# Moving the prologue's roots, key/value weights and casts between engines, and reordering its first loads

### Which function is being tuned?

```python
def layer_norm(x, gamma):
    mu = jnp.mean(x, axis=-1, keepdims=True)
    var = jnp.mean(jnp.square(x - mu), axis=-1, keepdims=True)
    return (x - mu) / jnp.sqrt(var + EPS) * gamma
xn = layer_norm(x, gamma)            # x itself comes out of a layer norm
ctx = layer_norm(context, ctx_gamma)
q = (xn @ Wq).reshape(b, n, heads, dim_head).transpose(0, 2, 1, 3) * scale
kv = ctx @ Wkv
k, v = (kv[..., :dim_head], kv[..., dim_head:])
sim = jnp.einsum('bhid,bjd->bhij', q, k)
sim = jnp.where((mask == 0)[:, None, None, :], -jnp.inf, sim)
attn = jax.nn.softmax(sim, axis=-1)
out = jnp.einsum('bhij,bjd->bhid', attn, v)
...
x = x + _L0_xattn_ref(_layernorm(x, axis=-1), ctx_1024, mask_BxS2_ik0, ...)
x = x + _L0_attn_ref(_layernorm(x, axis=-1), ...)
x = x + _L0_ffn_ref(_layernorm(x, axis=-1), ...)
x = x + _L1_xattn_ref(_layernorm(x, axis=-1), ctx_1024, ...)
x = x + _L1_attn_ref(_layernorm(x, axis=-1), ...)
x = x + _L1_ffn_ref(_layernorm(x, axis=-1), ...)
```

### What does the change do?

GpSimd computes the roots of `x` and of the first four context tiles with one `pow` each, and scales and splits the key/value weights. The high parts of the two query weight blocks come from casting DMAs on GpSimd's queue instead of ScalarE copies. The sum behind the flag moves to ScalarE, and only the tail of the mask is prepared ahead of the branch. Four instead of eight context tiles get their statistics ahead of the branch, and the second root group is computed among the later query steps. Engines no longer wait for all constants at their start. The other half of `x` and the second weight block are loaded once the first weight block has landed; the small bias and scale columns are loaded after the attention's loads. There are 14 idle matmuls instead of 28. In the diff a line of dots stands for small hunks left out (new semaphores and constants, dropped waits at the start, the waits for the key/value weights, the issue of the first casting DMA, the moved head mask and column loads).

```diff
...
@@ -563,9 +569,9 @@
             return {"t": ("ctx_lo", n + 1), "m": ("mask_copied", n + 1), "k": ("k_lo", n + 1), "v": ("v_lo", n + 1),
                     "o": ("ot_lo", n + 1)}[kind]
-        STAT_GROUPS = ((0, 2), (2, 4), (4, 6), (6, 9), (9, 12), (12, 16))
+        STAT_GROUPS = ((0, 1), (1, 2), (2, 4), (4, 6), (6, 9), (9, 12), (12, 16))
         group_of = {b: q for q, (b0, b1) in enumerate(STAT_GROUPS) for b in range(b0, b1)}
-        newton_at = {1: 2, 3: 3, 6: 4, 9: 5}
+        newton_at = {1: 3, 3: 4, 6: 5, 9: 6}
         EARLY = 4 * TAIL_TILES
         stats_in = {0: (0, 8), 1: (1, 7), 2: (1, 7), 3: (2, 6), 4: (2, 6), 5: (2, 6), 6: (1, 6), 7: (1, 6), 8: (1, 7)}
         assert EARLY + sum(j1 - j0 for j0, j1 in stats_in.values()) == TAIL_TILES * B
...
@@ -706,23 +712,24 @@
                     pe.wait_ge(z_lo, HT * (hf + 1))
                 if n >= 4:
                     pe.wait_ge(q_lo, n - 3)
-                if n == 3:
-                    x_wait(pe, "shared_free", 1)
                 product(psum[:, n % 4], [(cut(w_of(("q", i)), lambda x: x[:, k, m * P:(m + 1) * P]),
                                           cut(yT, lambda x: x[:, k, hf * 512:(hf + 1) * 512])) for k in range(KC)])\
                     .then_inc(q_ready, 1)
-            idle_products(psum[:, 0, :], 16)
+            idle_products(psum[:, 0, :], 8)
             for t in range(HT):
                 turn_z(t)
-            idle_products(psum[:, 0, :], 12)
+            idle_products(psum[:, 0, :], 6)
             for n in range(8):
                 query(n)
-                if n == 0:
+                if n == 1:
+                    pe.wait_ge(const_ready, CONSTS)
                     pe.wait_ge(flag_part, 1)
                     pe.matmul(FLAG, ones[0:B, :], small[0:B, 152:153], start=True, stop=True).then_inc(XN["shared_ready"], 1)
-                if 3 <= n < 7:
-                    turn_z(n + 1)
+                if n == 5:
+                    x_wait(pe, "shared_free", 1)
+                if 2 <= n < 6:
+                    turn_z(n + 2)
             def attend(nkt):
                 v = xmap(nkt)
...
@@ -997,6 +1005,7 @@
                 for n in range(8, 16):
                     query(n)
                 pe.wait_ge(q_lo, 16)
+                pe.wait_ge(kv_ready, 1)
                 attend(FULL_TILES)
             with pe.If(head_rows_used < 1):
                 attend_short()
...
@@ -1509,19 +1512,20 @@
                 ins.then_inc(q_hi, 1)
             scaled(0)
-            weight_hi(0)
             for t in range(1, HT):
                 scaled(t)
                 turned_z(t - 1)
             turned_z(HT - 1)
+            act.wait_ge(mask_loaded, 16)
+            act.activation(mask_f[0:B, 0:SCTX - TAIL], mask_i[0:B, 0:SCTX - TAIL], ACT.Square, accum_out=small[0:B, 152:153])\
+                .then_inc(flag_part, 1)
+            act.wait_ge(const_ready, CONSTS)
             for n in range(8):
                 query(n)
-                if n == 0:
-                    weight_hi(1)
-                if 3 <= n < 7:
-                    turned_z(n + 1)
                 if 2 <= n < 6:
-                    scaled(n + 2)
+                    turned_z(n + 2)
+                if 1 <= n < 5:
+                    scaled(n + 3)
             def attend(nkt):
                 v = xmap(nkt)
...
@@ -2082,8 +2082,7 @@
                 settle(dve)
                 for u in range(HT):
                     ins = dve.bn_aggr(mvs[h][:, u, :], stats[:, u, :])
-                c.link(ins)
-                yield from rstd_in_steps(c, HT, mvs[h], nws[h], True)
+                ins.then_inc(z_moments, 1)
             def centred(t):
                 dve.scalar_tensor_tensor(out=z[:, t], in0=X[:, t], scalar=mvs[t // HT][:, t % HT, 0:1], in1=gamma_row,
@@ -2094,27 +2093,16 @@
                 dve.wait_ge(z_hi, t + 1)
                 dve.tensor_tensor(yT[1][:, :, sl], quad(psum[:, 4 + t % HT]), yT[0][:, :, sl], ALU.subtract).then_inc(z_lo, 1)
-            def first_masks(c):
-                head = SCTX - HEAD_ROWS
+            head = SCTX - HEAD_ROWS
+
+            def tail_mask():
                 dve.wait_ge(mask_loaded, 16)
-                c.link(dve.memset(maskadd[0:B, SCTX:KEYS], MASKED))
-                c.link(dve.tensor_scalar(maskadd[0:B, 0:head], mask_i[0:B, HEAD_ROWS:SCTX], 0.0, MASKED, ALU.is_equal, ALU.mult))
-                c.link(dve.tensor_scalar(maskadd[0:B, head:SCTX], mask_i[0:B, 0:HEAD_ROWS], 0.0, MASKED, ALU.is_equal, ALU.mult))
-                c.link(dve.tensor_scalar(mask_f[0:B, 0:SCTX - TAIL], mask_i[0:B, 0:SCTX - TAIL], 0.0, None, ALU.not_equal))
-                dve.tensor_reduce(small[0:B, 152:153], mask_f[0:B, 0:SCTX - TAIL], AX.X, ALU.max).then_inc(flag_part, 1)
-
-            def kv_weights(c):
-                dve.wait_ge(wkv_loaded, 32)
-                for k in range(KC):
-                    ins = dve.tensor_scalar(wkv_f[:, k], wkv_f[:, k], cols[:, C_CGAMMA + k:C_CGAMMA + k + 1], None, ALU.mult)
-                c.link(ins)
-                for i in range(2):
-                    ins = dve.tensor_copy(wk[0][:, :, i * XD:(i + 1) * XD], wkv_f[:, :, 0:XD])
-                c.link(dve.tensor_copy(wv[0], wkv_f[:, :, XD:2 * XD]))
-                for i in range(2):
-                    sl = slice(i * XD, (i + 1) * XD)
-                    dve.tensor_tensor(wk[1][:, :, sl], wkv_f[:, :, 0:XD], wk[0][:, :, sl], ALU.subtract)
-                c.link(dve.tensor_tensor(wv[1], wkv_f[:, :, XD:2 * XD], wv[0], ALU.subtract))
+                dve.tensor_scalar(maskadd[0:B, head - TAIL:head], mask_i[0:B, SCTX - TAIL:SCTX], 0.0, MASKED, ALU.is_equal, ALU.mult)
+
+            def head_mask():
+                dve.memset(maskadd[0:B, SCTX:KEYS], MASKED)
+                dve.tensor_scalar(maskadd[0:B, 0:head - TAIL], mask_i[0:B, HEAD_ROWS:SCTX - TAIL], 0.0, MASKED, ALU.is_equal, ALU.mult)
+                dve.tensor_scalar(maskadd[0:B, head:SCTX], mask_i[0:B, 0:HEAD_ROWS], 0.0, MASKED, ALU.is_equal, ALU.mult)
             def query(n):
                 hf, i, m = n // 8, n // 4 % 2, n % 4
@@ -2159,7 +2147,10 @@
                     dve.wait_ge(stat_used, t + 1)
                     for u in range(4):
                         ins = dve.bn_aggr(tail["mv"][0:R, t - 3 + u, :], stats[0:R, u, :])
-                    later(ins)
+                    if t == TAIL_TILES - 1:
+                        ins.then_inc(tail_moments, 1)
+                    else:
+                        later(ins)
             def inverse_roots(q):
                 t0, t1 = (4 * b for b in STAT_GROUPS[q])
@@ -2192,33 +2183,28 @@
             c = piece()
             run(z_norms(c, 0))
             dve.wait_ge(gamma_loaded, 16)
+            dve.wait_ge(z_moments, 1)
             for t in range(HT):
                 centred(t)
-            first_masks(c)
             for t in range(HT):
                 low(t)
-            second = z_norms(c, 1)
+            dve.wait_ge(const_ready, CONSTS)
+            run(z_norms(c, 1))
+            tail_mask()
+            dve.wait_ge(z_moments, 2)
             for n in range(8):
-                if n < 3:
-                    some(second, 3 if n == 2 else 1)
-                if 2 <= n < 6:
-                    centred(n + 2)
-                if 4 <= n < 8:
-                    low(n)
-                if n == 1:
+                if 1 <= n < 5:
+                    centred(n + 3)
+                if 3 <= n < 7:
+                    low(n + 1)
+                query(n)
+                if n == 2:
                     x_wait(dve, "shared_ready", 1)
                     dve.tensor_scalar(flag[:], FLAG, 0.5, None, ALU.is_gt).then_inc(XN["shared_free"], 1)
                     x_wait(dve, "shared_free", 1)
                     finished(flag_ready)
-                if n == 7:
-                    kv_weights(c)
-                query(n)
                 if n >= 4:
                     tile_stats()
-                    tile_stats()
-            run(inverse_roots(0))
-            dve.wait_ge(cols_loaded, 16 * 8)
-            c.link(dve.tensor_scalar(cols[:, C_OMR:C_OMR + 8], cols[:, C_MUR:C_MUR + 8], -1.0, 1.0, ALU.mult, ALU.add))
             close(c)
             def attend(nkt):
@@ -2404,6 +2390,8 @@
                     later(ins)
                 for n in range(8, 16):
                     tile_stats()
+                    if n < 12:
+                        tile_stats()
                     if n == 12:
                         ctx_low(0, 0)
                         ctx_low(0, 1)
@@ -2412,10 +2400,12 @@
                         ctx_low(0, 3)
                     if n == 14:
                         keys_low(0)
+                    if n == 11:
+                        run(inverse_roots(1))
                     query(n)
                 values_low(0)
                 maximum(0)
-                roots = inverse_roots(1)
+                roots = inverse_roots(2)
                 some(roots, 4)
                 maximum(1)
                 ctx_low(1, 0)
...
```

(106 more changed lines are left out.)

### What did one profiled run look like?

One profiled execution on the slowest core, in us unless ns is written; L12 is line 12 of the kernel. 1 busy time (PEld: TensorE's weight loads), 2 busy tenths in 40 slices (PEclk: granted clock), 3 DMA queues, 4 the chain that ended last, 5 costly groups with the idle time before them and its releaser, 6 DMA issues.

```text
span 1384.8 us, 29031 instructions
## 1 busy us (share of the span) xinstructions
PE 1256.5 (91%) x11394; PEld 726.4 (52%) x11502; DVE 861.7 (62%) x2053; ACT 584.0 (42%) x1169; POOL 383.4 (28%) x328
## 2 busy tenths in 40 slices
PE   6878899999999999999988869998899998699998
PEld 3446687788544444444444554444445555465553
DVE  6869999988432222003666684869885565656751
ACT  3547899999432222220323262322222433242520
POOL 3001100000143233222141110532440089994300
PEclk9989999999999999999999999999999998789999
DMA  8214453210344236752113110433540011110001
GB/s 230 68 56 124 121 171 112 85 50 26 62 123 105 76 91 138 221 142 76 46 18 88 37 47 0 110 90 93 142 122 1 0 33 34 61 63 1 1 24 38
DMA packets 73926, 108.30 MB, mean 78 GB/s; under 512 B 14920, under 2 KB 31816, under 8 KB 73800
## 3 DMA queue, kind: packets, MB, share of 16 engines
q1 hardware_dynamic: 49288, 74.73, 17.2%
q0 software_dynamic: 18816, 23.07, 9.6%
q10 hardware_dynamic: 5696, 8.76, 2.0%
HBM read 121.22 MB, written 2.10 MB: 89 GB/s over the span
## 4 chain that ended last, share of the span: by engine, by line
PE 68%; DVE 22%; issue 4%; ACT 4%; DMA 1%; DVEq 0%; POOL 0%; POOLq 0%; ACTq 0%
PE psum L677 41%; PE psum L1029 7%; PE psum L1356 4%; PE psum L686 3%; PE psum L915 2%; DVE stats L2157 2%; DVE big L2373 2%; DVE big L2367 2%; PE psum L1041 2%; PE psum L692 1%; PE psum L890 1%; DVE big L2125 1%; DMA ybuf<-in_ctx_dram 1%; PE psum L1174 1%; PE psum L1087 1%
## 5 line engine op out<-in xcount | busy, mean ns | idle before, releaser
L677 PE MATMUL psum<-y_mem,ring_hi 128*128 128x512 bf16 x867 | 266.3, 387 | 11.5 <-DVE y_mem L2095 4.1
L3158 POOL TENSOR_TENSOR ring_lo<-stage,ring_hi 128x512 bf16<-128x512 f32 x128 | 150.3, 1198 | 192.6 <-DMA ring_hi<-in_L_xattn_Wff_dram 76.0
L677 PE MATMUL psum<-ring_hi,y_mem 128*128 128x512 bf16 x551 | 165.2, 385 | 5.9 <-DVE ring_lo L2715 3.3
L677 PE MATMUL psum<-y_mem,ring_lo 128*128 128x512 bf16 x440 | 169.8, 386 | 0.3
L677 PEld LDWEIGHTS psum<-y_mem,ring_hi 128*128 (+1 forms) x896 | 87.3, 99 | 112.4 <-issue 9.9
L1478 ACT ACTIVATE big<-psum 100x512 bf16<-100x512 f32 (+3 forms) x208 | 109.4, 559 | 26.7 <-PE psum L686 21.0
L677 PE MATMUL psum<-ring_lo,y_mem 128*128 128x512 bf16 x347 | 115.4, 384 | 4.9 <-issue 1.7
L3153 POOL DMA_DIRECT2D ring_hi<-in_L_xattn_Wff_dram x12 | 9.6, 799 | 348.3 <-DVE big L2392 308.5
L2481 DVE TENSOR_TENSOR side<-psum,ybuf 128x512 f32<-128x512 f32 x32 | 22.1, 692 | 117.5 <-ACT ybuf L1723 117.5
L677 PEld LDWEIGHTS psum<-ring_hi,y_mem 128*128 128x128 bf16 x576 | 56.8, 99 | 72.3 <-issue 8.3
L2373 DVE TENSOR_TENSOR big<-psum,big 100x512 bf16<-100x512 f32 x128 | 87.0, 679 | 9.0 <-ACT big L1478 8.4
(11 more groups left out here) (298 smaller groups left out, 2829.0 us busy)
## 6 DMA issues: line engine op xcount, KB each, us to landing
big<-in_ctx_dram SPq DMA_DIRECT2D x64, 200.0 KB
stage<-in_L_xattn_Wff_dram SPq DMA_DIRECT2D x12, 1024.0 KB, 5.4
ybuf<-in_ctx_dram SPq DMA_DIRECT2D x50, 200.0 KB
ring_hi<-in_L_xattn_Wff_dram POOLq DMA_DIRECT2D x12, 512.0 KB, 7.4
ybuf<-in_L_ffn_W_fc_dram ACTq DMA_DIRECT2D x16, 256.0 KB, 3.1
ybuf<-in_L_ffn_W_proj_dram ACTq DMA_DIRECT2D x16, 256.0 KB, 4.5
stage<-in_L_ffn_W_fc_dram SPq DMA_DIRECT2D x4, 1024.0 KB, 5.2
stage<-in_L_ffn_W_proj_dram SPq DMA_DIRECT2D x4, 1024.0 KB, 5.1
```

The source lines that it names most:

```text
L677: ins = pe.matmul(bank, l, r, start=n == 0, stop=n == len(passes) - 1)
L3158: ins = pool.tensor_tensor(lo[:, k], src[:, k], hi[:, k], ALU.subtract)
```

### How long did it take before?

| what | us |
|---|---|
| median of 3 runs | 1389.11 |
| the profiled execution's own time | 1386.77 |
| its span in the trace | 1384.8 |
| TensorE matmul busy | 1256.5 (91% of the span) |
| VectorE busy | 861.7 (62%) |
| ScalarE busy | 584.0 (42%) |
| GpSimd busy | 383.4 (28%) |
| first softmax exponent (ScalarE, in the chain of waits) starts at | 96.18 |

### What did the forecast say?

VectorE was taken to bound the first eight query steps, and TensorE once VectorE was relieved. First query 19 + TensorE 54 + branch 4 + gaps 5 = 82 instead of 96 us, so 1389 - 14 = 1375 us, range 1368 to 1382.

### Faster or slower?

The kernel now needs 0.64% less time.

The changed kernel takes 1380.65 us (median of 8 runs, 1376.75 to 1384.62) against 1388.72 us for the kernel before (8 runs beside it): a ratio of 0.9936, 95% interval 0.9921 to 0.9950, or 8.9 us less with 7 to 11 as its interval (the medians alone differ by 8.1). The profiled execution after has a span of 1378.7 us, 6.1 less than the 1384.8 of before.

What follows compares the result with a forecast made beforehand.

Steps and rivals of the forecast that it cites:

- VectorE's relief: First eight query steps: VectorE, busy 33.61 of 39.00 us, bounds them; roots, key/value weights and mask passes leave it.
- The first query at 19 us: Start: first query at 19 instead of 22.90 us, gated by GpSimd's split (13.67 to 19.84) once the masks are gone.
- The sum: Stretch before the first softmax: 19 + 54 + 4 + 5 = 82 us instead of 96, 14 us less.
- 54 for TensorE's work: From the first query on: TensorE's busy time in two windows before the change, 31.16 + 22.75 = 53.9 us.
- 4 for the branch: At the branch: a cost of about 4 us, from the 3.99 us idle before 66.11.
- 5 for gaps and a low clock: Before the first softmax: an allowance of 5 us for gaps and a low clock behind fewer idle products.
- TensorE bounds from there: From the first query at 19 us on, TensorE bounds; its work in both windows is 53.9 us.
- where VectorE has 8 us free: Behind the branch: about 5.5 us of moved statistics and a root chain enter a stage with 8 us of VectorE free.
- GpSimd's load stays hidden: GpSimd's new load, 6.17 us a split and about as much for key/value weights needed near 65 us, costs no time.
- The slower case: Second weight read delays x and weights by 10 us, moved 5.5 us paid in full: about 1391 us; slower chance 0.04.
- the rest run as before: After the first 96 us, from the first softmax on: the change does not act there.

### Why was the prediction right in kind and too large?

The prediction was 1375 us, 14 less than before, with 1368 to 1382 as its range. The measured 1380.65 us is faster, as forecast, and in the range; the gain of 8.9 us (7 to 11) is about two thirds of the 14. "First exponent" below is the first softmax exponent, up to which the prediction put the whole gain: it moved from 95.46 to 85.08 us, 10.4 us earlier. "The branch" is the place where every engine reads the flag of the mask.

- **Main cause: VectorE's relief, right.** The prediction said that VectorE bounds the first eight query steps and that roots, key/value weights and mask passes, taken off it, are the gain. VectorE's work ahead of the branch fell by 17.5 us, from 50.01 us (of the first 62.2, in the kernel before) to 32.49 (of the first 47.0), and its first work behind the branch moved from 66.11 to 50.45 us, 15.7 earlier. Windows of the kernel before and of the changed kernel, with VectorE's busy time as the third after the length:

```profile
0.00:62.20 62.20, 45.29 (x182) 20.89 (x187) 50.01 (x121) 24.62 (x42) 13.00 (x24) 0.89 0.57 166
```

```profile
0.00:47.00 47.00, 36.17 (x157) 17.86 (x161) 32.49 (x58) 21.71 (x35) 23.30 (x42) 0.93 0.79 228
```

  With only the new loads and casts put into the kernel before, and VectorE's work left as it was, it took 1.0013 of the time before: nothing. With VectorE relieved and the old loads and casts put back it took 0.9941, against 0.9936 for the whole change. Putting the key/value weights alone (2.7 us) back on VectorE moved its first work behind the branch to 52.42. The change also puts the steps in another order (the second half of `x` is turned one step earlier, TensorE waits for the flag's read later), and no run isolates that. VectorE was idle for only 6.2 us between its first instruction at 6.00 and 62.2 us in the kernel before, so by estimate another order of the same work can account for no more than that of the 15.7. What the roots and the mask passes gave singly was not measured.
- **The first query at 19 us: nearly right.** It came at 19.97. The low parts of `x`, no longer behind the mask passes, were ready at 18.97 instead of 22.64, and six idle matmuls instead of twelve stand in front of it. GpSimd's root gained nothing here: ScalarE scaled the first tile of `x` at 12.37 us, against 12.28 before. Not foreseen: ScalarE's table load of 1.28 us, which the kernel before did at 7.62 us while it waited for data, now starts at 11.08, when GpSimd's root is there, and so lies in the chain; and the six idle matmuls last until 20.18 us, while the weights' low parts were ready at 19.01.
- **The sum: one term right by luck.** The prediction added 19 us to the first query, 54 for TensorE's work, 4 for the branch and 5 for gaps and a low clock: 82. Measured were 19.97, then 54.05 busy and 11.06 idle: 85.08. The 54 came from two windows of the kernel before that leave out 62 to 66 us, in which TensorE was busy 4.00 of 4.00 us; between its first query and its first exponent it was busy 58.01. The changed kernel took 54.05 for as many matmuls, with the granted clock at 0.95 instead of 0.91. The low clock that was feared behind fewer idle matmuls did not come in the first query steps: it was 1.00 from 20 to 46 us. The branch cost TensorE nothing, since it worked on from 43.85 to 59.51 us; 8.00 of its 11.06 us idle are one wait behind the branch. Both stretches, from the first query to the first exponent, before and after, TensorE's busy time first:

```profile
22.90:95.46 72.56, 58.01 (x301) 28.08 (x306) 54.99 (x130) 33.52 (x57) 4.50 (x4) 0.91 0.30 92
```

```profile
19.97:85.08 65.11, 54.05 (x302) 27.32 (x306) 48.92 (x106) 31.49 (x54) 14.51 (x20) 0.95 0.36 114
```

  So the 10.4 us are 2.9 by the earlier first query, 4.0 by shorter matmuls and 3.5 by less idle time (14.55 us before).
- **TensorE bounds from there: right up to the branch, wrong behind it.** Up to 43 us the chain of waits is TensorE's. Behind the branch the prediction moved 5.5 us of VectorE work (four statistics and a root chain) into a stage "where VectorE has 8 us free", by VectorE's busy time of 21.62 in 30.00 us. This is the step that failed. The free time lies late in that stage, while TensorE is at work; in front of it VectorE was busy 9.51 of the 10 us from 66 to 76 us, and the added work stands in front:

```profile
66.00:76.00 10.00, 6.14 (x35) 3.34 (x34) 9.51 (x19) 6.42 (x12) 0.00 (x0) 1.00 0.20 62
```

  From the branch to the first exponent the kernel took 34.63 us instead of 29.35, 5.3 more. TensorE reached its fourth context tile 17.06 us behind VectorE's first work there instead of 10.58, 6.5 more: about 2.3 for the four statistics, 0.4 for their aggregation, 2.6 for the root chain and 1.1 in which VectorE waited for ScalarE. TensorE's own wait there grew from 4.50 to 8.00 us. It won 1.2 back behind that wait, where its clock rose sooner: the next query's matmuls took 3.94 us of the chain instead of 5.15. With the second root chain on GpSimd the 17.06 became 14.38 us; with the four statistics ahead of the branch again it was 13.22.
- **GpSimd's load stays hidden: right for the weights, not for the first context roots.** It finished the key/value weights at 35.69 us, far ahead of their use at 72.67. But its roots of the first four context tiles, from 47.02 to 48.76 us, lie in the chain: ScalarE waits for them until 48.86, scales the tiles and only then evicts the query for which VectorE stands idle 1.09 us. With eight statistics ahead of the branch GpSimd had these roots 4.5 us earlier, and VectorE did not wait. The weights took 6.9 us on GpSimd against 2.7 on VectorE. The Trainium skill, "GPSIMD Engine Reference", section "Engine selection", gives about twice VectorE's time for two-input operations and about line rate for one input. The two-input subtractions of the weights took 2.4 us on GpSimd and 1.1 on VectorE, which agrees with the first half; the scaling of the weights, a one-input operation, took 0.71 us a piece on GpSimd and 0.22 on VectorE, so the measurement goes against the second half.
- **The slower case**, that the second read of the weights would hold x back by 10 us, did not come: the first query was earlier.

The prediction let the rest run as before. By the first exponent the profiled execution was 10.4 us ahead, at its end 6.1. The other 4 went in the later blocks: between the same two table loads of ScalarE the kernel before took 863.4 us and the changed kernel 868.0. The markers, in the timeline of the changed kernel and in that of the kernel before:

```profile
353.17 1.28 ACT L1727 ACT_TABLE_LOAD   x1
...
1221.15 1.28 ACT L1915 ACT_TABLE_LOAD   x1
```

```profile
1225.75 1.28 ACT L1911 ACT_TABLE_LOAD   x1
```

The first of these stands at 362.35 us in the kernel before. Whether the change has a part in this is not shown. In one execution each, the same stretch took 868.9 us with only the new loads and casts in the kernel before, and in the variants of the changed kernel 872.7 (old loads and casts), 871.5 (key/value weights on VectorE), 864.4 (second roots on GpSimd) and 864.3 (eight statistics ahead). So it spreads by 9 us, in no order that follows the prologue's work. Part of the difference may be the granted clock: around the first marker it was 1.00 in the kernel before (350 to 370 us), 0.91 in the changed kernel (340 to 360 us), and 0.91 with only the new loads and casts (350 to 370 us). What decides it was not isolated. Over all runs the gain is 8.9 us, so on average about 1.5 of the 10.4 were lost, with 7 to 11 as the interval of the gain.

### What carries over to other kernels?

Free time of an engine in a stage counts only where it lies: before moving work into a stage, find the wait that ends last there and see on which side of it the engine is idle. Work on the engine that bounds the stretch ahead of a join counted almost whole (2.7 us of weights, put back on VectorE, cost 2.0 us at the branch), while new loads and casts gave nothing on their own. A sum of busy times must cover the whole stretch: here two windows left out 4.0 us of TensorE's work. An idle gap of TensorE cost time twice here: the 8.00 us themselves, and matmuls at half the clock for 3.9 us behind them. Closing the gap to 5.11 us did not give the second part back: the matmuls behind it ran at half the clock for 6 us.

### What did the runs show of the hardware?

- GpSimd's `pow` on four columns of 128 rows took 1.40 us the first time and 1.03 us later; with three small operations around it, 1.74 us in all for a context group (47.02 to 48.76 us), it does the work of a chain of fourteen small VectorE operations, 2.64 us. Its rows in the changed kernel, with the table load that it releases:

```profile
9.59 1.40 POOL L3140 TENSOR_TENSOR nw<-nw,small 128x4 f32<-128x4 f32 x1
...
22.26 1.03 POOL L3140 TENSOR_TENSOR side<-side,small 128x4 f32<-128x4 f32 x1
```

```profile
11.08 1.28 ACT L1499 ACT_TABLE_LOAD   x1 [11.08 <-POOL nw L3140]
```

- TensorE was idle from 59.5 to 67.5 us. From 65 to 71.4 us it was granted 0.50, and from 75 us on 1.00, the levels of 1.2 and 2.4 GHz; its pairs of matmuls show the rise at about 71.4 us (1.06 us ahead of it, 0.62 behind it). The Trainium skill, "TensorE: Matmul & The Clock Gate", section "What's actually happening", says that the throttled state is the default and that activity releases it; this trace agrees. With a gap of 5.11 instead of 8.00 us (second root chain on GpSimd) the clock fell all the same, 0.50 from 65 to 71 us, and returned at the same time, about 71.4 us. The changed kernel's stretch:

```profile
65.00:71.40 6.40, 3.89 (x12) 1.65 (x13) 5.99 (x10) 0.95 (x2) 0.00 (x0) 0.50 0.10 33
```
